# A fused attention and feed-forward block: lead of three steps, reordered steps, last batch by halves

**Profiler page.** The page is one execution under the profiler, slowest core; times in us unless marked ns, Lnnn a source line. Parts: engine busy times, 40 slices in busy tenths (PEclk is TensorE's granted clock), DMA queues, the critical chain, the costliest instruction groups (busy, mean ns, idle before and its releaser), DMA issues.

```text
span 77.7 us, 1369 instructions
## 1 busy us (share of the span) xinstructions
PE 62.6 (81%) x497; PEld 38.6 (50%) x497; DVE 37.0 (48%) x85; ACT 32.5 (42%) x66; POOL 28.7 (37%) x48
## 2 busy tenths in 40 slices
PE   2997996699999899799899988599894999237900
PEld 2965854467562666465556563356552555013400
DVE  3025336816256556667784578792743200850040
ACT  6014534031015767646635773553855248101040
POOL 4707940059988998920373022200033000300000
PEclk9999999955555999999999999999999999995555
DMA  1863000000000000000000000000102000010001
GB/s 15 217 130 114 0 0 0 0 1 2 0 0 2 9 0 2 1 5 2 0 8 2 1 1 2 4 9 26 43 2 68 8 0 0 0 67 0 0 0 67
DMA packets 3374, 1.57 MB, mean 20 GB/s; under 512 B 1576, under 2 KB 3368, under 8 KB 3368
## 3 DMA queue, kind: packets, MB, share of 16 engines
q1 hardware_dynamic: 2640, 1.48, 6.7%
q10 hardware_dynamic: 696, 0.00, 0.5%
q0 software_dynamic: 32, 0.00, 0.0%
HBM read 0.92 MB, written 0.52 MB: 19 GB/s over the span
## 4 chain that ended last, share of the span: by engine, by line
PE 48%; POOL 22%; DVE 14%; issue 7%; ACT 6%; POOLq 0%; DVEq 0%
PE M L532 11%; POOL pick L209 8%; PE OB L555 7%; POOL pick L230 6%; PE E L539 5%; PE XB L602 4%; DVE zz L388 4%; PE M L453 3%; PE XB L598 3%; PE XA L476 3%; POOL K L215 3%; DVE mx L373 3%; ACT ex L321 2%; POOL Q L217 2%; DVE ot L397 2%
## 5 line engine op out<-in xcount | busy, mean ns | idle before, releaser
L373 DVE TENSOR_REDUCE mx<-M 128x2 f32<-128x512 f32 x32 | 20.5, 683 | 12.3 <-PE M L532 12.2
L321 ACT ACTIVATE ex<-E 128x512 f32<-128x512 f32 x32 | 17.4, 595 | 15.9 <-PE E L539 15.9
L532 PE MATMUL M<-K,Q 32*128 32x256 f32 x128 | 21.0, 450 | 2.2 <-DVE mx L373 1.2
L539 PE MATMUL E<-Q,K 32*128 32x256 f32 x128 | 19.1, 417 | 0.4 <-ACT ex L321 0.3
L532 PEld LDWEIGHTS M<-K,Q 32*128 32x128 f32 x128 | 13.0, 210 | 8.7 <-issue 3.8
L539 PEld LDWEIGHTS E<-Q,K 32*128 32x128 f32 x128 | 11.5, 193 | 2.1 <-issue 1.3
L209 POOL TENSOR_SCALAR pick<-qidx_f 128x128 f32<-128x128 f32 x16 | 10.2, 642 | 1.2
L247 POOL TENSOR_TENSOR res<-yr,x 128x256 f32<-128x256 f32 x3 | 2.2, 731 | 19.8 <-DVE yr L439 19.8
L555 PE MATMUL OB<-ex,vp 128*32 128x256 f32 x128 | 8.6, 385 | 0.1
L439 DVE TENSOR_TENSOR yr<-XB,r 128x256 f32<-128x256 f32 x4 | 1.7, 424 | 11.1 <-ACT r L307 11.1
L598 PE MATMUL XB<-ot,wx_t 128*128 128x256 f32 x8 | 2.7, 418 | 4.1 <-DVE ot L397 4.1
(11 more groups left out here) (76 smaller groups left out, 71.7 us busy)
## 6 DMA issues: line engine op xcount, KB each, us to landing
xs<-in_x_dram SPq DMA_DIRECT2D x4, 128.0 KB, 2.4
Q<-mxt SPq DMA_DIRECT2D x32, 1.0 KB
out_dram<-res SPq DMA_DIRECT2D x4, 128.0 KB, 1.8
wqkv_n<-in_L_conv_Wqkv_dram SPq DMA_DIRECT2D x1, 192.0 KB, 3.0
wproj_n<-in_L_conv_Wproj_dram SPq DMA_DIRECT2D x1, 64.0 KB, 2.8
wffn_n<-in_L_ffn_W_dram SPq DMA_DIRECT2D x1, 64.0 KB, 2.6
qidx_i<-in_L_ffn_qidx_dram SPq DMA_DIRECT2D x1, 64.0 KB, 2.5
bin<-in_L_conv_bqkv_dram ACTq DMA_DIRECT2D x3, 0.5 KB
```

What stands on the lines that cost most here:

```text
L321: act.activation(ex[:, w % NE, :, :].rearrange("p t q -> p (t q)"), E[:, w % NX, :], ACT.Exp, scale=float(D) ** -0.5).then_inc(ex_ok, 1)
L373: dve.tensor_reduce(mx[:, g % 2, :].rearrange("p (t i) -> p i t", t=NT)[:, i], M[:, n % NM, :].rearrange("p (t k) -> p t k", t=NT), AX_X, ...
L532: last = pe.matmul(M[:, (n + k) % NM, t * T:(t + 1) * T], Q2[r, b, e, t * P:(t + 1) * P], K1[r, b, e, :], start=True, stop=True)
L539: last = pe.matmul(E[:, (w + k) % NX, t * T:(t + 1) * T], K1[r, bv, ev, t * P:(t + 1) * P], Q2[r, bv, ev, :], start=True, stop=True)
```

**Starting point.**

| what | before |
|---|---|
| median of 3 runs | 79.67 us (79.65 to 81.05) |
| profiled execution: time, span | 79.58 us, 77.7 us |
| busy in the span: PE, DVE, ACT, POOL | 62.6, 37.0, 32.5, 28.7 us |
| mean granted TensorE clock | 0.884 |

**Reference program.**

```python
x = x + _L0_conv_ref(_ln_c(x), gamma, beta, Wqkv, bqkv, Wproj, bproj)   # norm, softmax(QK'/4)V, projection
t = _to_tokens(x)
t = t + _L0_ffn_ref(_ln_t(t), qidx, scales, W)                          # (norm(t) @ w_lora.T) @ W.T
x = _from_tokens(t, x)
```

**Modification.** The lead of the maxima falls from four steps to three, and the exponentials take the units in order. Fixed tables replace the rules by which norms, projections and products with V are put into steps; the first norms of batches 1 and 2 use bank XB and come earlier, the one of batch 1 before step 0. The maxima are transposed and sent for each unit, and the first score product takes every second token, so that they arrive in token order. Score matmuls wait for their own bank and not for a pair. In the last batch, exponentials, products with V and all that follows go by halves of 128 tokens, and projection, centring and feed-forward use weights joined ahead (`wj_t`). Eight more warming turns run at the start, two fewer later.

```diff
-    LAG = 4
+    LAG = 3
+        wj_t = sb("wj_t", [P, 2, C])
+        xb = sb("xb", [P, T])
-        mx, mxt = sb("mx", [P, 2, 32]), sb("mxt", [P, 2, 32])
+        mx, mxt = sb("mx", [P, 2, NT, 32]), sb("mxt", [P, 2, NT * 32])
...
+        CENTRE = {2: 2, 6: 3}
+        VARIANCE = {3: 2, 8: 3}
+        KQ = {1: 1, 4: 2, 10: 3}
+        VALUES = {2: 1, 6: 2, 12: 3}
+        WX, BPV, W2, JOIN = 0, 1, 9, 14
+        OUT = {10: 0, 14: 1}
+        FFN = {12: 0}
+        HQ = T // 2
+        bank_xc = lambda b: XB if b in (1, 2) else XA
...
# SyncE: qidx and scales are loaded ahead of wproj and wffn
-            for g in range(NGRP):
+            for u in range(NU):
...
-                for i in range(NR):
-                    sp.dma_start(Q2[32 * i + row:32 * i + row + 1, b, e, :], mxt[i::16, g % 2, :]).then_inc(m_in[g % 2], 16)
+                for i in row_groups(u):
+                    sp.dma_start(Q2[32 * i + row:32 * i + row + 1, b, e, :], mxt[i::32, u % 2, :]).then_inc(m_in[u % 2], 16)
...
# GpSimd
+            picks(0, 9)
+            mask(1)
+            picks(9, len(NF4))
+            mask(2)
+            n, half = 1 + len(NF4), len(NF4) // 2
+            while half:
...
+            divide(0)
+            mask(3)
+            pool.wait_ge(bpv_ok, 1)
+            pool.tensor_scalar(xb[:, :], xs[:, L, :], bpv[:, 0:1], None, ALU.add).then_inc(xb_ok, 1)
+            divide(1)
+            add_back(0)
+            add_back(1)
+            add_back(2)
# ScalarE, behind the steps
+            exponentials(NU - 3)
+            rstd2(1)
+            half_exponentials(28, 0, E[:, 0, :])
+            half_exponentials(29, 0, E[:, 1, :])
+            half_exponentials(30, 0, M[:, 0, :])
+            half_exponentials(31, 0, M[:, 1, :])
+            half_exponentials(28, 1, E[:, 0, :])
...
+            square2(2)
...
+            last_square(0)
+            rstd2(2)
+            last_square(1)
+            last_rstd(0)
+            last_rstd(1)
# VectorE
+            norm1(0)
             dve.wait_ge(b3_ok, 1)
...
-            norm1(0)
...
+            norm1(1)
+            for s in range(NU):
...
+                maximum(2 * s)
+                if s in OUT:
+                    residual(OUT[s])
...
+                maximum(2 * s + 1)
+                turn_maxima(s)
...
+            def divide_half(h, bank):
+                dve.wait_ge(pe_av, 9 + h)
+                dve.transpose(z_h[h], bank[:, :, 0:HQ]).then_inc(zz_ok, 1)
...
+                dve.transpose(ot[:, 1, h * HQ:(h + 1) * HQ], n_h[h].rearrange("p k d -> p (k d)")).then_inc(ot_ok, 1)
...
+            divide_half(0, OB)
+            divide_half(1, XA)
+            scaled(2)
+            last_sum(0)
+            last_sum(1)
# TensorE
-            keep_warm(10, M[:, 0, 0:P])
+            keep_warm(18, M[:, 0, 0:P])
             centre(0)
...
             variance(0)
-            keep_warm(2, M[:, 0, 0:P])
...
-                    if n + 1 >= NM:
-                        pe.wait_ge(max_ok, n + 2 - NM)
...
-                    w = 2 * (s - LAG)
-                    if (s - LAG) % 2 == 0:
-                        pe.wait_ge(m_in[gv % 2], 64 * (gv // 2 + 1))
-                    if w >= NX:
-                        pe.wait_ge(ex_ok, w + 2 - NX)
+                    w = 2 * v
+                    pe.wait_ge(m_in[v % 2], 32 * (v // 2 + 1))
...
-                            last = pe.matmul(M[:, (n + k) % NM, t * T:(t + 1) * T], Q2[r, b, e, t * P:(t + 1) * P],
+                            if t == 0 and n + k >= NM:
+                                pe.wait_ge(max_ok, n + k + 1 - NM)
+                            last = pe.matmul(M[:, (n + k) % NM, t * T:(t + 1) * T], Q2[r, b, e, t::2],
                                              K1[r, b, e, :], start=True, stop=True)
...
+                            if t == 0 and NX <= w < 2 * NU - 2:
+                                pe.wait_ge(ex_ok, w + k + 1 - NX)
+                            bank = E[:, (w + k) % NX, :] if w < 2 * NU - 2 else M[:, k, :]
...
+                if s % 2 and s >= 5:
+                    attend((s - 5) // 2)
...
+            scores(NU)
+            feed_forward(1)
+            scores(NU + 1)
+            project_out(2)
+            scores(NU + 2)
+            attend_half(6, 0, OB)
+            centre2(2)
+            attend_half(6, 1, XA)
+            attend_half(7, 0, OB)
+            attend_half(7, 1, XA)
+            feed_forward(2)
...
+            def centred(h):
+                pe.wait_ge(ot_ok, L + 1 + h)
+                pe.matmul(last_bank[h][:, 0:HQ], wj_t[:, 0, :], ot[:, 1, half(h)], start=False, stop=True).then_inc(pe_xc2, 1)
...
+            fixed_part(0)
+            fixed_part(1)
+            centred(0)
+            centred(1)
...
+            sums(0)
+            last_variance(0)
+            last_variance(1)
+            sums(1)
```

More of the change, by code:

```diff
@@ L39, in metaformer_kernel @@
     NU = 2 * NGRP
-    LAG = 4
-    Q4 = 4
-    assert C == P and NT == 2 and D == 16 and T == 256 and LAG % 2 == 0
+    LAG = 3
+    assert C == P and NT == 2 and D == 16 and T == 256 and LAG % 2 == 1
     x_v = x.rearrange("b c h w -> b c (h w)")
@@ L125, in metaformer_kernel @@
             "pe_x1", "x1_ok", "pe_xc2", "sq2_ok", "pe_y", "ln2_ok", "r2_ok", "yr_ok", "res_ok"))
-        stored = sem("stored")
+        last_ok, stored = sem("last_ok"), sem("stored")
         L = B - 1
         STEPS = NU + LAG
-        def group_of(unit):
-            return unit // 2
+        CENTRE = {2: 2, 6: 3}
[7 more added lines that the diff above has]
+        bank_xc = lambda b: XB if b in (1, 2) else XA
+        M2 = M[:, 2, :].rearrange("p (a q) -> p a q", a=2)
+        bank2 = lambda b: M2 if b == 2 else XB
+        last_bank = (XB[:, :, :].rearrange("p a q -> p (a q)"), E[:, 0, :])
+        last_x1 = (last_bank[0][:, HQ:2 * HQ], E[:, 1, 0:HQ])
+        last_y = (last_bank[0][:, 3 * HQ:4 * HQ], E[:, 1, HQ:2 * HQ])
         def row_groups(unit):
             return (2 * (unit % 2), 2 * (unit % 2) + 1)
[L137 to L160, removed]
         block = ctx.enter_context(nc.Block())
@@ L218, in mask @@
                                        ALU.mult, ALU.add).then_inc(q2_ok, 1)
[L220 to L247, removed]
@@ new lines, in divide, with add_back @@
+            def divide(b):
+                pool.wait_ge(rden_ok, b + 1)
+                if b >= 2:
+                    pool.wait_ge(ot_ok, b - 1)
+                pool.tensor_tensor(zn[:, b % 2, :, :].rearrange("p k (e d) -> p e k d", e=2), zz[:, b % 2, :, :, 0:D],
+                                   rden[:, b % 2, :, :].unsqueeze(3).to_broadcast([P, 2, 8, D]), ALU.mult).then_inc(zn_ok, 1)
+            def add_back(b):
+                pool.wait_ge(yr_ok, b + 1)
+                pool.tensor_tensor(res[:, b, :], yr[:, b % 2, :], x1[:, b % 2, :], ALU.add).then_inc(res_ok, 1)
@@ new lines, in _ @@
+            picks(0, 9)
[4 more added lines that the diff above has]
+            while half:
+                pool.wait_ge(nf4_step, n)
+                pool.tensor_tensor(pick[:, 0:half, :], pick[:, 0:half, :], pick[:, half:2 * half, :], ALU.add).then_inc(nf4_step, 1)
+                n, half = n + 1, half // 2
+            pool.wait_ge(nf4_step, n)
+            pool.tensor_tensor(lora_s[:, :, :], pick[:, 0, :].rearrange("o (j k) -> o j k", k=NF4_BLOCK),
+                               scale_s[:, :].unsqueeze(2).to_broadcast([P, C // NF4_BLOCK, NF4_BLOCK]),
+                               ALU.mult).then_inc(lora_ok, 1)
@@ L283, in keep_v, with square2, rstd2, exponentials @@
                                bank.rearrange("p (x d) -> p x d", d=D), ACT.Copy).then_inc(v_ok, 1)
+            def square2(b):
+                act.wait_ge(pe_xc2, b + 1)
+                act.activation(sq2[:, b % 2, :], bank2(b)[:, 0, :], ACT.Square).then_inc(sq2_ok, 1)
+            def rstd2(b):
+                act.wait_ge(pe_y, b + 1)
+                act.activation(ln2[:, b % 2, :], bank2(b)[:, 1, :], ACT.Ln, bias=eps2[:, 0:1]).then_inc(ln2_ok, 1)
+                act.wait_ge(ln2_ok, b + 1)
+                act.activation(r2[:, b % 2, :], ln2[:, b % 2, :], ACT.Exp, scale=-0.5).then_inc(r2_ok, 1)
+            def exponentials(v):
+                for w in (2 * v, 2 * v + 1):
+                    act.wait_ge(pe_s, w + 1)
+                    if w >= NE:
+                        act.wait_ge(pe_av, (w - NE) // 4 + 1)
+                    act.activation(ex[:, w % NE, :, :].rearrange("p t q -> p (t q)"), E[:, w % NX, :], ACT.Exp,
+                                   scale=float(D) ** -0.5).then_inc(ex_ok, 1)
             square1(0)
             rstd1(0)
+            square1(1)
             act.wait_ge(pe_k, 1)
@@ L291, in _ @@
                                scale=keep2[:, e:e + 1]).then_inc(k1_ok, 1)
+            rstd1(1)
             keep_v(0, M[:, 2, 0:T])
[L293 to L325, removed]
@@ new lines, in half_exponentials @@
+            def half_exponentials(w, h, bank):
+                act.wait_ge(pe_s, w + 1)
```

(229 more changed lines are left out.)

183 lines of the change are left out of this document (61 added, 122 removed).

**Outcome.** New time over old: 0.8615, so faster.

The kernel after takes 68.74 us (median of 4 runs, 68.45 to 68.83) against 79.77 us for the kernel before on the same chip: a ratio of 0.8615 with a 95% interval of 0.8579 to 0.8652. The profiled execution's span falls from 77.7 to 66.7 us and its mean granted clock rises from 0.884 to 1.0. TensorE's busy time falls by only 2.6 us, 62.6 to 60.0; its share of the span rises from 81% to 90%. So 8.4 of the 11.0 us that the span lost are idle time of TensorE (15.1 to 6.7 us).

A forecast was written before the change was run, and what follows sets the result against it. The prediction took TensorE as nearest to a limit, busy 8.46 of 10 us between 40 and 50 us. Its terms, 1.5 - 3.8 + 0.3 - 6.7 = -8.7, take 79.67 to 71.0 us, range 67.5 to 75.0.

The forecast's parts named there:

- Eight more turns cost 1.9 us, an earlier norm returns 0.4: +1.5.: Start, before step 0: eight added warming turns cost 1.9 us, the first norm ahead of the biases may return 0.4; +1.5.
- Three lead steps of 2.8 us: -3.8.: Lead, from step 0 to the first step with both kinds of scores: three steps take 8.4 us, not four 12.15; -3.8.
- The third batch's masks no longer behind the sum of the picks.: Lead: third batch's masks no longer wait for the sum of the picks; a reason within the lead's -3.8 us, not sized alone.
- Thirteen full steps of 2.6 us: +0.3.: Full steps, up to the first without maxima: thirteen of 2.6 us, not twelve of 2.79, through waits by bank; 33.8 us, +0.3.
- From step 16 to the last block transpose 8.0 us, the closing chain 5.5.: End: 11.28 us becomes 8.0 (-3.3); last block transpose to last addition's end, 8.91, becomes 5.5 by halves and joined product (-3.4).
- The strongest way to a slower kernel: the clock stays at 0.50 through the full steps.: Most full steps at 3.4 us each would add 10.4 us, about 81.4 in all; slower by over 2% given 0.07.

**Why the prediction was right, and where its sum was off.**

The main cause of the 11.0 us has two halves, and neither is fewer matmuls: the kernel after runs more of them, 555 against 497. About 5.1 us are TensorE's clock and GpSimd's order: when the kernel before was given only earlier picks on GpSimd and warming turns in TensorE's gaps, it ran at a clock of 1.00 nearly throughout, its lead, full steps and end together were 5.1 us shorter, and it took 74.68 us, a ratio of 0.9332 to the kernel before on the same chip. The other 5.9 us net are structure, by difference: a lead and an end with one step less each, denser steps, and the last batch by halves, less 1.5 us for a later start. Of these, taking the change back showed 1.5 us for the waits by bank and 1.57 for the halves with the joined weights; the shorter lag and the new order of the work were not varied alone.

- *"Eight more turns cost 1.9 us, an earlier norm returns 0.4: +1.5."* Step 0 began 1.48 us later (9.83 to 11.31), and with ten turns put back the kernel after fell from 68.74 to 67.01 us. Right in size, though two variants of the kernel after with the same eighteen turns came to step 0 at 10.23 and 10.64 us.
- *"Three lead steps of 2.8 us: -3.8."* This is the step of the sum that was most off: it measured -5.62, with steps of 2.18 us. The prediction read the granted clock of 0.50 between 17 and 22 us and took no term for it. With TensorE's gaps in the lead filled, the kernel before's own four steps took 9.72 us at a clock of 1.00 instead of 12.15, with GpSimd's picks moved ahead or not, so 2.43 us were the clock; the other 3.19 are one step of 2.43 less and three that are 0.25 shorter. Neither the lag nor the second batch's norm ahead of step 0 was varied by itself, so within these 3.19 us only the arithmetic speaks. The kernel after pays for a low clock there too: with ten turns at the start, one run lost its clock in the lead, and its three steps took 9.26 us.
- *"The third batch's masks no longer behind the sum of the picks."* The mechanism was right, and the kernel before shows what it was worth: with the lead's gaps filled alone, TensorE gained 2.8 us by step 7 and lost it to a 3.08 us wait for GpSimd; step 8 began at 33.21 us as before. With the picks moved ahead step 8 began at 30.21 us, and the kernel after has no wait of TensorE for GpSimd behind its first 1.5 us.
- *"Thirteen full steps of 2.6 us: +0.3."* It measured -0.31, with 2.55 us a step. Waits by bank were named as the reason, and put back to pairs they cost 1.5 us over thirteen steps (34.62 instead of 33.15). With waits by pair TensorE is busy 9.10 us between 40 and 50 us, with waits by bank 9.80. They are about half of it: in the kernel before, clock and GpSimd's order alone brought a step from 2.79 to 2.69 us.
- *"From step 16 to the last block transpose 8.0 us, the closing chain 5.5."* They measured 7.47 and 6.30; the sum, -6.42, is close to the -6.7 forecast, but the shares differ. The first part gained more, and not by the halved exponentials: with the last batch whole it still took 7.89 us against 11.28. The closing chain gained less, and this is the term that was sized for the wrong reason: halves and the joined product were given 3.4 us, but they brought 1.15 (7.45 us with the last batch whole, 6.30 after), and 1.47 were the clock (8.91 to 7.44 in the kernel before at 1.00). The trace shows one limit of the halves: VectorE takes them one after the other, from 58.46 to 61.06 us, and TensorE waits 0.56 us for the second.
- *"The strongest way to a slower kernel: the clock stays at 0.50 through the full steps."* The opposite happened: it stayed at 1.00, in all four runs by the mean. Yet the concern was real. In the kernel before with eased GpSimd and only the lead's gaps filled, the clock fell in the steps without maxima, and all four runs stayed at 81.0 us though step 16 began 3.1 us earlier.

The time, 71.0 us forecast and 68.74 measured, missed by 2.3 us: the lead gave 1.8 us more than forecast and the full steps 0.6. That it came so near is partly luck. The sum has no term for a clock that rises, though clock and GpSimd's order were about 5.1 of the 11.0 us; in the closing chain the clock made up for halves that brought a third of their term.

The kernel before with the lead's gaps filled and GpSimd eased lost its clock between 57 and 58 us with no idle time of TensorE over 1.03 us since 46 us, and turns at such waits held it in all four runs. The Trainium skill, TensorE: Matmul & The Clock Gate, section "A second HAM failure mode: psum-queue depth-cycling", tells of a kernel in which TensorE idled briefly between groups of matmuls, often enough that its clock went back and forth between its two levels. This case agrees in part: the kernel before as it was has the same wait of 1.03 us, ending at 59.88 us, and its clock stayed at 1.00 until about 70 us.

**What to carry to other kernels.**

When a kernel's clock falls in several places and another engine hands out work late, mending one or two of these may show nothing: filling the lead's gaps gave 80.97 us, filling them with GpSimd eased 81.03, and filling the gaps at the end too 74.68. Read the granted clock by stretch before sizing a step, and price a restructured stretch at the clock that the denser work will have. Let a product wait for the one bank that it writes: that was worth 1.5 us over thirteen steps here. It was not what held the clock, which was 0.99 to 1.0 with waits by pair as well.

**What the runs showed that was not expected.**

The clock could fall with TensorE almost always busy. In one run of the kernel after with ten turns at the start it was 0.50 from 14 to 20 us, though TensorE had been busy 4.82 of 5 us between 8 and 13 us with no idle time over 0.16 us. Nor did idle time ahead of a fall decide it by itself. In the kernel before with the lead's gaps filled and GpSimd eased, TensorE was busy 1.83 of 3 us between 54 and 57 us, then the clock fell; the mean clock was 0.51 from 60 to 68 us, with TensorE busy all of these 8 us. With that wait filled it was busy 2.74 of the same 3 us and the clock stayed at 1.00. But the kernel before as it was, busy 1.83 of 3 us between 57 and 60 us, kept its clock until about 70 us. What decides between these cases is open.

A higher mean clock did not mean a shorter time: with the lead's gaps filled the kernel before ran at 0.932 and took 80.88 us in the profiled run, at 0.884 without them 79.58. What counted was where the clock fell: in the lead it hid behind GpSimd, in the steps without maxima and the closing chain it was paid.

The start is not fixed either: with the same eighteen turns step 0 began at 10.23, 10.64 and 11.31 us in three kernels. The first centring took 0.45 us in the first two and 0.85 us in the third; the profile gives a clock of 1.00 there in all three, so the cause is open.
